# Attention stage of a two-chain transformer kernel: TensorE and VectorE order changed, first norm of chain 0 in token halves

### What does this kernel compute?

```python
Q = fmap(x @ Wq[i] + bq[i])          # fmap(t) = elu(t) + 1
K = fmap(x @ Wk[i] + bk[i])
value = x @ Wv[i] + bv[i]
KV = jnp.einsum('nsh,nsh->nh', K, value)
Ksum = jnp.sum(K, axis=1)
Z = 1.0 / (Q * Ksum[:, None, :] + EPS_ATTN)
V = Q * KV[:, None, :] * Z
attn_out = gelu(V @ Wo[i] + bo[i])
x = _ln(attn_out + residual, ln1_s[i], ln1_b[i])      # norm 1
residual = x
h = gelu(x @ W1[i] + b1[i])          # 128 -> 512
ff_out = gelu(h @ W2[i] + b2[i])     # 512 -> 128
x = _ln(ff_out + residual, ln2_s[i], ln2_b[i])        # norm 2
```

### What was edited?

On VectorE:

- norm 1 of chain 0 (residual sum, statistics, means, GpSimd's power, ScalarE's gelu before it) goes from one piece of 256 tokens to two halves; chain 1's small operations (`over_ksum`, `sum_value`, `mean_v`) and `attend(l, 1)` stay behind it, ahead of `full1_half(l, 0, ...)`;
- chain 1's norm 2: its second residual sum moves ahead of its first means, and the next layer's `min_k` of chain 0 ahead of its second means; `min_q` of chain 0 moves ahead of chain 1's first normalised half.

On TensorE, `proj_v(l, 0)` and (from layer 1 on) `bias_k(l, 1)` move ahead of the transposes of chain 1's normalised halves, and one `keep_warm` matmul of each of these layers is gone. The means get a semaphore for each chain.

```diff
@@ TensorE
         proj_q(l, 0)
         if l == 0:
             keep_warm(m.ps_h[0], 1, 3)
-        turn_z2(l - 1, 1)
         proj_v(l, 0)
-        bias_k(l, 1)
         if l > 0:
-            keep_warm(m.ps_h[0], 1, 1)
+            bias_k(l, 1)
+        turn_z2_half(l - 1, 1, 0)
+        turn_z2_half(l - 1, 1, 1)
+        if l == 0:
+            bias_k(l, 1)
         proj_qk_halves(l, 1)
@@ ScalarE
         exp_k(l, 1)
-        gelu_o(l, 0)
+        for j in range(BLK):
+            gelu_o_half(l, 0, j)
         log_den(l, 1)
@@ VectorE
     for l in range(LAYERS):
-        min_k(l, 0)
+        if l == 0:
+            min_k(l, 0)
+        min_q(l, 0)
         z_half(l - 1, 1, 1, 0)
-        min_q(l, 0)
         if l == 0:
             enter_z(1)
         z_half(l - 1, 1, 1, 1)
...
         sum_kv(l, 1)
-        res1(l, 0)
-        stats(l, 0, 0)
-        means(l, 0, 0)
+        res1_half(l, 0, 0)
+        stats_half(l, 0, 0, 0)
+        res1_half(l, 0, 1)
+        means_half(l, 0, 0, 0)
+        stats_half(l, 0, 0, 1)
         over_ksum(l, 1)
+        means_half(l, 0, 0, 1)
         sum_value(l, 1)
         mean_v(l, 1)
-        z(l, 0, 0)
+        z_half(l, 0, 0, 0)
+        z_half(l, 0, 0, 1)
         attend(l, 1)
         full1_half(l, 0, 0)
         full1_half(l, 0, 1)
...
-        for j in range(BLK):
-            res2_half(l, 1, j)
-            stats_half(l, 1, 1, j)
-            means_half(l, 1, 1, j)
+        res2_half(l, 1, 0)
+        stats_half(l, 1, 1, 0)
+        res2_half(l, 1, 1)
+        means_half(l, 1, 1, 0)
+        stats_half(l, 1, 1, 1)
+        min_k(l + 1, 0)
+        means_half(l, 1, 1, 1)
@@ GpSimd
-        rstd(l, 0, 0)
+        for j in range(BLK):
+            rstd_half(l, 0, 0, j)
```

More of the change, by code:

```diff
@@ L248, in macaron @@
         s.y2 = per_chain(sem, "y2")
-        s.means1 = sem("means1")
-        s.means2 = sem("means2")
+        s.means1 = per_chain(sem, "means1")
+        s.means2 = per_chain(sem, "means2")
         s.stats2 = per_chain(sem, "stats2")
@@ L534, in up_halves @@
             pe.wait_ge(s.w1_loaded, DMA * (l + 1))
-            pe.wait_ge(s.y1[c], l + 1)
+            pe.wait_ge(s.y1[c], BLK * (l + 1))
         pe.wait_ge(s.x1_full[c], BLK * l + j + 1)
@@ L549, in up @@
             pe.wait_ge(s.x1_full[c], BLK * (l + 1))
-            pe.wait_ge(s.y1[c], X_STEPS[c] * (l + 1))
+            pe.wait_ge(s.y1[c], BLK * (l + 1))
         last = pe.matmul(m.ps_h[c][:, k * SEQ:(k + 1) * SEQ], m.w1[:, l, k, :], m.x_fm[0][c][:, :],
@@ L590, in down_half, with turn_z2_half @@
             last.then_inc(s.ff_down[c], 1)
+    def turn_z2_half(l, c, j):
+        pe.wait_ge(s.z2[c], BLK * (l + 1) + j + 1)
+        pe.transpose(turned_z2_homes(m, c)[j], m.z[1][c][:, j, :], m.ident[:, :]).then_inc(s.turned_z2[c], 1)
     def turn_z2(l, c):
[L594 to L598, removed]
+        for j in range(BLK):
+            turn_z2_half(l, c, j)
     def turn(F, c):
@@ L1108, in means_half @@
             return
+        if l == 0 and c == 0 and i == 0 and j == 0:
+            dve.wait_ge(s.eps_records, 2 * CHAINS)
         dve.wait_ge((s.stats1, s.stats2)[i][c], BLK * l + j + 1)
-        dve.bn_aggr(m.mv[i][c][:, j, :], m.st[i][c][:, j, :]).then_inc((s.means1, s.means2)[i], 1)
+        dve.bn_aggr(m.mv[i][c][:, j, :], m.st[i][c][:, j, :]).then_inc((s.means1, s.means2)[i][c], 1)
     def z_half(l, c, i, j):
@@ L1436, in rstd_half @@
     def rstd_half(l, c, i, j):
-        pool.wait_ge((s.means1, s.means2)[i], BLK * l + j + 1)
+        pool.wait_ge((s.means1, s.means2)[i][c], BLK * l + j + 1)
         pool.tensor_tensor(m.rstd[i][c][:, j:j + 1], m.mv[i][c][:, j, 1:2], m.minus_half[:, 0:1], ALU.pow).then_inc(
```

### What does the profiler show before the change?

How to read it: one execution, slowest core, us unless ns; L and a number is a source line. 1 busy time by engine, 2 the same in 40 slices (tenths; PEclk the granted TensorE clock), 3 DMA queues, 4 the chain that set the end, 5 groups by cost and what they waited for, 6 DMA issues and landing times.

```text
span 198.8 us, 3859 instructions; the slowest of 8 cores (197.4 to 198.8 us)
## 1 busy us (share of the span) xinstructions
PE 182.1 (92%) x1267; PEld 160.4 (81%) x1267; DVE 143.2 (72%) x591; ACT 137.7 (69%) x269; POOL 41.4 (21%) x82
## 2 busy tenths in 40 slices
PE   7649999998999899989998999999899989998993
PEld 7539979886879688868987897888688969897893
DVE  1485789759875987598569767976697589757753
ACT  3337339848975896789578958895898589856430
POOL 3540410312121212111220123012301320214221
PEclk9957999999999999999999999999999999999999
DMA  6265556743000000000000000000000000000001
GB/s 134 56 189 163 158 163 175 196 126 101 0 5 0 2 0 3 0 0 2 3 0 0 0 5 0 5 0 0 0 3 0 2 0 3 0 0 3 0 0 54
DMA packets 12195, 7.72 MB, mean 39 GB/s; under 512 B 1032, under 2 KB 11024, under 8 KB 12176
## 3 DMA queue, kind: packets, MB, share of 16 engines
q1 hardware_dynamic: 11504, 6.95, 12.5%
q10 hardware_dynamic: 672, 0.52, 1.2%
HBM read 7.21 MB, written 0.26 MB: 38 GB/s over the span
## 4 chain that ended last, share of the span: by engine, by line
PE 42%; DVE 25%; ACT 17%; POOL 5%; issue 5%; DMA 3%; POOLq 0%; DVEq 0%; SPq 0%; ACTq 0%
PE ps_h L552 10%; PE ps_vo L577 7%; ACT L748 5%; PE ps_vo L588 4%; PE ps_h L538 3%; ACT e L789 3%; DMA x_tm<-in_x 3%; POOL rstd L1433 3%; PE ps_h L499 3%; DVE st L1104 2%; PE ps_vo L637 2%; DVE y L1090 2%; PE ps_h L509 2%; ACT rec L798 2%; DVE st L1135 2%
## 5 line engine op out<-in xcount | busy, mean ns | idle before, releaser
L748 ACT ACT_TABLE_LOAD x34 | 43.6, 1283 | 2.4 <-issue 1.8
L832 ACT ACTIVATE h<-ps_h,par 128x256 f32<-128x256 f32 x64 | 27.0, 473 | 7.8 <-PE ps_h L552 3.9
L1433 POOL TENSOR_TENSOR rstd<-mv,minus_half 128x2 f32<-128x2 f32 x16 | 11.2, 699 | 82.9 <-DVE mv L1144 82.9
L1439 POOL TENSOR_TENSOR rstd<-mv,minus_half 128x1 f32<-128x1 f32 x32 | 17.0, 541 | 43.7 <-DVE mv L1110 43.7
L412 PE MATMUL ps_k<-ones 128*128 128x128 f32 x192 | 24.4, 277 | 0.0
L552 PE MATMUL ps_h<-x_fm,w 128*128 128x256 f32 x96 | 23.4, 380 | 0.0
L412 PEld LDWEIGHTS ps_k<-ones 128*128 128x128 f32 x192 | 22.7, 192 | 0.0
L552 PEld LDWEIGHTS ps_h<-x_fm,w 128*128 128x128 f32 x96 | 17.0, 190 | 1.7
L577 PE MATMUL ps_vo<-w,h 128*128 128x128 f32 x128 | 17.1, 277 | 0.0
L577 PEld LDWEIGHTS ps_vo<-w,h 128*128 128x128 f32 x128 | 16.0, 195 | 1.3 <-issue 1.3
L1153 DVE TENSOR_SCALAR z<-y,mv,rstd 128x128 f32<-128x128 f32 x32 | 9.7, 345 | 9.7 <-POOL rstd L1433 9.7
(11 more groups left out here) (152 smaller groups left out, 434.3 us busy)
## 6 DMA issues: line engine op xcount, KB each, us to landing
w<-in_W SPq DMA_DIRECT2D x16, 256.0 KB, 3.2
qkv<-in_Wk SPq DMA_DIRECT2D x8, 64.0 KB, 2.8
qkv<-in_Wq SPq DMA_DIRECT2D x8, 64.0 KB, 2.7
qkv<-in_Wv SPq DMA_DIRECT2D x8, 64.0 KB, 3.0
wo<-in_Wo SPq DMA_DIRECT2D x8, 64.0 KB, 2.1
raw_tern<-in_w_up ACTq DMA_DIRECT2D x1, 256.0 KB, 3.9
x_tm<-in_x SPq DMA_DIRECT2D x2, 128.0 KB, 4.4
raw_tern<-in_w_down ACTq DMA_DIRECT2D x1, 256.0 KB, 5.6
```

The lines of the kernel that those rows point to most:

```text
L748: act.preload_act_table_set(name)
L832: act.activation(m.h[c][:, k, :], m.ps_h[c][:, k * SEQ:(k + 1) * SEQ], ACT.Gelu_apprx_tanh, bias=m.par[:, col:col + 1]).then_inc(s.gelu_h[ ...
L1433: pool.tensor_tensor(m.rstd[i][c][:, :], m.mv[i][c][:, :, 1], m.minus_half[:, :], ALU.pow).then_inc((s.rstd1, s.rstd2)[i][c], 1)
L1439: pool.tensor_tensor(m.rstd[i][c][:, j:j + 1], m.mv[i][c][:, j, 1:2], m.minus_half[:, 0:1], ALU.pow).then_inc((s.rstd1, s.rstd2)[i][c], 1)
```

### How long did it take before?

| | |
|---|---|
| median of 3 runs | 201.16 us (201.07 to 201.41) |
| the profiled execution, its own time | 200.73 us |
| its span on the slowest core | 198.8 us (all cores 197.4 to 198.8) |
| mean granted TensorE clock, all cores | 0.980 to 0.983 |
| busy: PE, DVE, ACT, POOL | 92%, 72%, 69%, 21% |
| chain that ended last: PE, DVE, ACT, POOL | 42%, 25%, 17%, 5% |

### Did it help?

About level: a run takes 0.46% less time than it did.

The changed kernel takes 200.21 us (median of 7 runs, 199.39 to 200.71), the kernel before 201.07 us (median of 7, 200.75 to 201.41): ratio 0.9954, 95% interval 0.9933 to 0.9975, so faster by about 0.9 us. The prediction was 200.1 us in a range of 198.9 to 201.4.

A forecast was written before the change was run, and what follows sets the result against it. The prediction took each layer as one chain of waits through VectorE, ScalarE and TensorE. It counted 0 before the feature map; from 0.05 us on VectorE and 0.16 on TensorE it took 0.13 a layer, 1.0 in eight: 200.1 us, range 198.9 to 201.4.

The forecast's parts named there:

- From the up projection on nothing changes: Feed-forward on TensorE: no change from the up projection on, so the change is worth what it moves before it, eight times.
- VectorE's swaps before the feature map are worth 0: Up to the feature map: chain 1's second z about 0.1 us later, Q's exp earlier takes it back; counted 0.
- Chain 1's projections end earlier, but only until ScalarE's exps: Before chain 1's exps: earlier projections gain nothing, as ScalarE's exps are in order behind chain 0's reciprocal; counted 0.
- Two gelu halves cost 0.06 us: Norm 1, ScalarE: halves take 0.45 us against 0.39 whole, so table load and chain 1's reciprocal come 0.06 us later.
- The halves of norm 1 are worth little: Norm 1, VectorE: chain 0's first z about 0.6 us earlier, but attend waits for chain 1's reciprocal; 0.05 us gained.
- 0.16 us on TensorE: After norm 1: output projection, then starting at 113.40 behind the second transpose, could start at 113.24.
- The slower ending: VectorE's z delay before the rounding paid in full: 0.06 us a layer lost, about 201.7 us; slower by over 0.2%: 0.15.

### Why the time came out where it did, and what the prediction had wrong

**The main cause.** The change is faster because TensorE starts chain 1's Q and K projections 0.38 us sooner in the layer (11.36 instead of 11.74 us after the layer's first up projection). Before, VectorE's clamp of chain 1's Q waited for its projection and started 0.04 us after it ended; now the two clamps of chain 1 run at VectorE's own pace, 0.15 us sooner. Their exps on ScalarE wait for them that much less, and ScalarE needs 1.19 us from chain 0's reciprocal to the table load where it needed 1.34. Norm 1 gives 0.02 us of this 0.15 back, so that an ordinary layer fell from 19.21 to 19.07 us. The granted clock was 1.00 in these layers before and after. Seven such layers make 1.0 us; the span of the seven layers fell by 1.06 us and the median by 0.9 us. TensorE's order alone, on the kernel before, gave the whole of it in the ordinary layer (19.06 us), and so did taking out the one `keep_warm` matmul ahead of these projections and nothing else (19.06 us, 200.19 us against 201.29). With TensorE's order put back and all the rest of the change kept the kernel took 202.05 us against 201.26, slower than before.

**What the prediction said, step by step.**

- *From the up projection on nothing changes.* Right. From the up projection to chain 0's logarithm it is 11.93 us in both kernels, and the shortening lies between chain 0's reciprocal and the table load.
- *VectorE's swaps before the feature map are worth 0: z, chain 1's normalised rows, comes 0.1 us later, the exp of Q takes it back.* Right in the changed kernel: the rounding starts 0.11 us later, and the logarithm at the same place in the layer. They are worth 0 only while TensorE has room; with TensorE's order put back, the later z reached the projections and the layer was 19.35 us.
- *Chain 1's projections end earlier, but only until ScalarE's exps, which are in order behind the reciprocal, so this is worth 0.* This is the step that failed: it was worth 0.15 us a layer. In the kernel before, the reciprocal ends at 107.79 and the next exp starts at 107.78, which looks like an engine without a gap. But two ACTIVATEs that wait for nothing start closer than that: 0.41 to 0.42 us apart where the first takes 0.51. Before the change they were 0.50 apart, and each of the two exps started 0.03 us after its clamp on VectorE ended. The first wait was as long as the overlap it took away, so no row showed it as idle time, and the chain of waits put it down to ScalarE; the rest of the 0.15 us is mostly at the second exp, 0.40 us after the first before and 0.35 now. Page "ScalarE: Activation LUTs" of the Trainium skill says, in its section "What ACT_TABLE_LOAD costs", that back-to-back ACTIVATEs overlap by about 93 ns. The trace agrees: 0.51 - 0.42 = 0.09 us with the `keep_warm` taken out, and 0.10 in the changed kernel.
- *Two gelu halves cost 0.06 us.* Right: 0.45 us against 0.39, and table load to table load is 1.76 us against 1.70.
- *The halves of norm 1 are worth little, because attend of chain 1, the product that gives V, waits for its reciprocal; 0.05 us on VectorE.* The wait is right: VectorE stands idle for 0.21 us before attend. The size is not. The 0.05 us was what should be left after the 0.06 us of the gelus, and its figures had attend start 0.04 us after its reciprocal ended (112.82, then 112.86). It started 0.11 us after it (112.15, then 112.26). From the reciprocal's start to attend it is 0.62 us where it was 0.66, so 0.04 us was won and 0.06 lost. With norm 1 put back whole, the kernel took 200.35 us and its layer was 19.06.
- *0.16 us on TensorE, where the output projection waits behind the second transpose; 0.13 us a layer in all, in eight layers.* Wrong. The sum let the projection start 0.03 us after attend's product ended (113.21, then 113.24). It starts 0.14 to 0.15 us after it in both kernels (113.26, then 113.40; 112.61, then 112.76), though the transpose now ends 0.32 us ahead of it. That the transpose ended at 113.38 before was a coincidence, and nothing was won on TensorE. From the table load behind chain 1's exps to the output projection it is 4.78 us before and 4.80 after: norm 1 as a whole, gelu included, gave -0.02 us.
- *The slower ending, a VectorE delay paid in full.* It did not occur, though the kernel with TensorE's order put back shows that such a delay can be paid.

The forecast of 200.1 us lay close to the 200.21 measured, but by luck: its sum was made of the wrong parts. The 0.13 us a layer at norm 1, where nothing was won, stood in for 0.15 us at the exps, which it counted as 0.

**What stays open.** Some layers are up to 0.25 us longer than their neighbours at a granted clock of 1.00. There is one among the seven in the changed kernel, and there are two in the kernel before and in each of four variants: TensorE's order alone, the same with `keep_warm` kept, `keep_warm` alone taken out, and the change with norm 1 whole. Together they move the total by 0.25 us or less from one of these kernels to another, and their cause was not tried. Nor do the layers explain why TensorE's order alone had a median of 200.66 us and the kernel without the one `keep_warm` 200.19: their ordinary and their longer layers are the same within 0.03 us. It was also not tried whether moving attend behind the next step of chain 0 (`full1`) would make the halves pay.

### What carries over to other kernels?

Read an in-order engine by the distance from start to start, and compare it with the distance of the same pair where nothing is waited for: a wait shorter than the usual overlap shows as no idle time at all. Where an operand ends 0.03 us before its user starts, and this in every layer, the user waits for it, whatever the chain of waits names. In these runs a filler matmul was free where its engine would wait anyway; ahead of work that another engine needed next it cost up to its full length, and by taking it out alone one learns what a reordering around it is worth.

### What did the runs show that was not expected?

- The same filler of 0.22 us cost 0.15 us a layer right ahead of chain 1's projections and nothing ahead of the two transposes, where TensorE waits for z anyway. A second one ahead of the projections cost 0.21 to 0.22 us more.
- The longer layers of the kernels before and after come at the same numbers of the layer on all eight cores, at a granted clock of 1.00. In the longest layer of the kernel before (19.45 us), of the changed one (19.32) and of the one with TensorE's order alone (19.31), VectorE's second residual sum of chain 1 already starts 0.22 to 0.23 us late, 1.34 to 1.35 us into the layer instead of 1.12. The other longer layer of the kernel before and of the one with TensorE's order alone, 19.30 us in both, shows no delay there. The cause isn't settled.
- The table load takes 1.28 us, and where its input is ready the next ACTIVATE starts 1.29 to 1.30 us after the load does, in every kernel measured here.
